# Retention and mixture-of-experts layer: layernorm 1 folded into centred weights, with x also loaded feature-major

**Profiler page.** The page is one execution under the profiler, slowest core; times in us unless marked ns, Lnnn a source line. Parts: engine busy times, 40 slices in busy tenths (PEclk is TensorE's granted clock), DMA queues, the critical chain, the costliest instruction groups (busy, mean ns, idle before and its releaser), DMA issues.

```text
span 134.8 us, 3596 instructions
## 1 busy us (share of the span) xinstructions
PE 127.9 (95%) x1359; PEld 101.0 (75%) x1359; DVE 101.7 (75%) x319; ACT 80.9 (60%) x146; POOL 44.9 (33%) x64
## 2 busy tenths in 40 slices
PE   5879899999999997999999999999999999999991
PEld 5778788989889886797686677866566665789991
DVE  3879999999989989619989732999547444359783
ACT  3349978645665469853484976369737444497240
POOL 6625499390847023309340540750020000000000
PEclk9999999999999999999999999999999999999999
DMA  3999900000000000087000003960059500000022
GB/s 104 299 373 340 328 19 0 5 5 2 5 0 5 0 5 0 24 333 275 5 0 5 0 0 123 368 219 0 5 158 377 170 2 0 0 0 2 5 78 78
DMA packets 8661, 12.53 MB, mean 93 GB/s; under 512 B 1298, under 2 KB 5676, under 8 KB 8644
## 3 DMA queue, kind: packets, MB, share of 16 engines
q1 hardware_dynamic: 7940, 11.71, 25.1%
q10 hardware_dynamic: 704, 0.59, 1.5%
HBM read 11.20 MB, written 1.10 MB: 91 GB/s over the span
## 4 chain that ended last, share of the span: by engine, by line
PE 87%; DMA 4%; ACT 4%; DVE 1%; issue 1%; ACTq 1%; DVEq 0%
PE bY L1282 18%; PE bU L1106 10%; PE bU L1108 9%; PE bU L1107 9%; PE bA L1182 6%; PE bA L1255 5%; PE bA L1150 4%; DMA W<-wqkvg 4%; PE bU L1201 4%; PE bU L1192 2%; PE bA L1176 2%; PE bU L1142 2%; PE bY L1106 1%; PE bM L1201 1%; PE bM L1227 1%; PE bM L1221 1%
## 5 line engine op out<-in xcount | busy, mean ns | idle before, releaser
L512 ACT ACTIVATE HB<-bU,UB 128x512 f32<-128x512 f32 x36 | 24.5, 687 | 23.0 <-PE bU L1108 22.5
L1282 PE MATMUL bY<-HG,DW 128*128 128x512 f32 x48 | 24.6, 594 | 0.0
L1106 PE MATMUL bU<-XH,UWH 128*128 128x512 f32 x36 | 22.9, 637 | 0.8 <-ACT HB L512 0.8
L894 DVE TENSOR_TENSOR HG<-CB,HB 128x512 f32<-128x512 f32 x24 | 16.0, 684 | 6.0 <-ACT HB L512 4.5
L358 POOL TENSOR_TENSOR RR<-SS,NHALF 128x8 f32<-128x8 f32 x8 | 13.1, 1641 | 18.9 <-DVE SS L789 18.9
L1107 PE MATMUL bU<-XL,UWH 128*128 128x512 f32 x36 | 14.2, 395 | 0.0
L1108 PE MATMUL bU<-XH,UWL 128*128 128x512 f32 x36 | 14.2, 394 | 0.0
L770 DVE TENSOR_TENSOR SC<-bA,MASK 128x512 f32<-128x512 f32 x16 | 10.2, 678 | 2.1 <-PE bA L1150 2.1
L1106 PEld LDWEIGHTS bU<-XH,UWH 128*128 128x128 f32 x36 | 6.8, 189 | 5.6 <-issue 5.3
L372 POOL TENSOR_SCALAR VE<-MV 128x2 f32<-128x2 f32 x8 | 2.4, 304 | 25.2 <-DVE MV L814 25.2
L1106 PE MATMUL bU<-WH,XH 128*128 128x256 f32 x34 | 10.5, 308 | 0.3 <-DVE XL L727 0.3
(11 more groups left out here) (175 smaller groups left out, 309.2 us busy)
## 6 DMA issues: line engine op xcount, KB each, us to landing
CB<-scratch SPq DMA_DIRECT2D x12, 512.0 KB, 6.1
ROT<-rotary_tables SPq DMA_DIRECT2D x8, 256.0 KB, 4.9
X<-x SPq DMA_DIRECT2D x7, 128.0 KB, 5.0
out<-OUT SPq DMA_DIRECT2D x7, 128.0 KB, 3.2
UW<-upw SPq DMA_DIRECT2D x1, 576.0 KB, 5.1
DW<-dnw SPq DMA_DIRECT2D x1, 576.0 KB, 4.3
W<-wqkvg ACTq DMA_DIRECT2D x1, 256.0 KB, 5.1
W<-wqkvg ACTq DMA_DIRECT2D x1, 128.0 KB, 3.1
```

The source lines that it names most:

```text
L512: act.activation(HB[:, k, :], bU[(g * (E + 1) + k) % 2][:, :], ACT.Silu, bias=UB[:, e:e + 1]).then_inc(hid.sem, 1)
L894: dve.tensor_tensor(HG[:, k % RING, :], CB[:, k - 1, :], HB[:, k, :], ALU.mult).then_inc(gated.sem, 1)
L1106: pe.matmul(out_, ah, bh, start=start, stop=False)
L1282: pe.matmul(bY[:, :], DW[:, e * P:(e + 1) * P], HB[:, 0, :] if k == 0 else HG[:, k % RING, :], start=(k == 0), stop=(k == E)).then_inc(dow ...
```

**Old kernel.**

- time, median of 3 runs (lowest to highest): 136.35 us (135.93 to 136.75)
- span of the profiled execution (no other time of its own is listed): 134.8 us
- busy: TensorE matmuls / VectorE / ScalarE / GpSimd: 127.9 / 101.7 / 80.9 / 44.9 us
- chain that ended last: TensorE / DMA / ScalarE: 87% / 4% / 4%
- DMA rate in the first five slices of 3.37 us: 104, 299, 373, 340, 328 GB/s
- expert weights UW: from issue to landing: 5.1 us
- granted TensorE clock: full in nearly all slices

**Task.**

```python
x = x + attn(layernorm(x))            # x: (2, 1024, 128), 4 heads, dk 32, dv 64
x = x + ffn(layernorm(x))             # 8 experts, top 2 of them, and a shared one

def attn(x):                          # x is the normalized input
    q, k = rotary(x @ Wq.T), rotary(x @ Wk.T)
    v, g = x @ Wv.T, x @ Wg.T
    scores = (q * dk ** -0.5) @ k.T * decay_mask
    o = scores @ v
    o_n = o * rsqrt(mean(o * o) + EPS) * g_norm_w     # per head
    return (o_n * (g * sigmoid(g))) @ Wo.T
```

**Patch.** A second copy of x with the features on partitions ("xt", arranged on the host) is loaded into a tile that aliases CB. TensorE multiplies the three weight parts with the centring matrix CEN = I - 1/128, so no mean has to be subtracted from x. The transposes, the centring and normalizing of x and their evictions are gone. ScalarE rounds xt to its high part, GpSimd subtracts it for the low part. No factor is put on q and k: gates are scaled by 1/std at eviction, values by its square, and the epsilon of the output norm is scaled with the variance. The first projection runs in unsplit fp32.

```diff
-NORM1, NORM2 = 2, 4
-FOLD = 2
+NORM2 = 4
+        XT = CB[:, 0:GROUPS, :].rearrange("r g n -> r (g n)")
+        WF = YM[:, 0:QK]
+        def early(g, p):
+            return p if g == 0 else g + 1
+        def early_tiles(j):
+            return slice(2 * j, 2 * j + 2) if j < 2 else slice((j - 1) * TILES, j * TILES)
...
# SyncE's loads
-            load_first_x(sp, 0)
-            load_x(sp, 1)
-            load_rotary(0)
-            load_x(sp, 2)
-            load_rotary(1)
+            load_xt(sp, 0)
+            load_x(sp, 0)
+            load_rotary(0)
+            load_xt(sp, 1)
+            load_rotary(1)
+            load_x(sp, 1)
+            load_xt(sp, 2)
+            load_x(sp, 2)
             load_x(sp, 3)
             sp.dma_start(CN[:, :], const).then_inc(ld_c.sem, 16)
             load_rotary(2)
             load_rotary(3)
+            load_xt(sp, 3)
             sp.dma_start(WO[:, :, :], wot).then_inc(ld_wo.sem, 16)
...
             sp.dma_start(UW[:, :], upw).then_inc(ld_up.sem, 16)
+            load_xt(sp, 4)
             for n in range(4, CHUNKS):
                 load_x(sp, n)
...
# GpSimd
+                pool.tensor_tensor(RV1[:, t], RS1[:, t], RS1[:, t], ALU.mult).then_inc(rv1.sem, 1)
+            def square_eps(g, p):
+                pool.wait_ge(ve1.sem, ve1.at(early(g, p)))
...
+                pool.tensor_scalar(SQ[:, p, :, :, DV], VE1[...], DV * EPS, None, ALU.mult).then_inc(sq_eps.sem, 1)
+            def low_x(j):
...
+                pool.wait_ge(xh1.sem, xh1.at(j))
+                pool.tensor_tensor(XL1[:, r, c], XT[:, early_cols(j)], XH1[:, r, c].bitcast(F32), ALU.subtract).then_inc(xl1.sem, 1)
...
# ScalarE
-            load_first_x(act, 1)
-            act.dma_start(W[:, 0:QK], wqkvg[:, 0:QK]).then_inc(ld_w[0].sem, 16)
-            act.dma_start(W[:, QK:], wqkvg[:, QK:]).then_inc(ld_w[1].sem, 16)
+            for i in (0, 2, 1):
+                act.dma_start(W[:, W_PART[i]], wqkvg[:, W_PART[i]]).then_inc(ld_w[i].sem, 16)
-            def x1_norm(g, p):
...
+            def x1_hi(j):
+                act.wait_ge(ld_xt[j].sem, 16)
+                if j > 2:
+                    for done in (qk, g_ps, v_ps):
+                        act.wait_ge(done.sem, done.at(j - 3, 1))
+                act.copy(XH1[...], XT[:, early_cols(j)]).then_inc(xh1.sem, 1)
...
# values: one copy of 512 columns became two scaled ones of 256 in groups 1 to 3; gates the same with RS1
+                act.wait_ge(rv1.sem, rv1.at(early(g, p)))
+                for b in range(2):
+                    last = act.activation(V[...], place("proj_v", g, p)[:, b * HV:(b + 1) * HV], ACT.Identity,
+                                          scale=RV1[...])
...
# VectorE: center1, x1_bias, x1_lo and the RS1 forms of rotary and rotate are gone
+            def full_w():
+                dve.wait_ge(w_ps[0].sem, 1)
+                dve.tensor_copy(WF, bA[:, 0, 0:QK]).then_inc(w_full.sem, 1)
+            full_w()
+            low_w(0)
             stats1(0, 0)
+            low_w(2)
+            rotary(0, 0)
+            low_w(1)
...
# TensorE: all eight x1_t pairs are gone
+            def centre(i):
+                pe.wait_ge(ld_w[i].sem, 16)
+                pe.matmul(bA[:, i, 0:QK], CEN[:, :], W[:, W_PART[i]], start=True, stop=True).then_inc(w_ps[i].sem, 1)
+            def project_whole(g, p, dst, done):
+                pe.wait_ge(ld_xt[early(g, p)].sem, 16)
+                pe.wait_ge(w_full.sem, 1)
+                for b in range(2):
+                    t = 2 * pair(g, p) + b
+                    last = pe.matmul(dst[:, b * QK:(b + 1) * QK], XT[:, t * P:(t + 1) * P], WF, start=True, stop=True)
+                last.then_inc(done.sem, 1)
...
+            keep_busy(5)
+            centre(0)
+            centre(2)
             proj_qk(0, 0)
+            centre(1)
+            proj_qk(0, 1)
             proj_g(0, 0)
-            after(xl1, 0, 1)
             proj_g(0, 1)
-            proj_qk(0, 1)
-            after(rparts, 0, 0)
             proj_v(0, 0)
```

More of the change, by code:

```diff
@@ L193, in retention_moe_kernel @@
         ld_x = [sig(f"ld_x{n}") for n in range(CHUNKS)]
+        ld_xt = [sig(f"ld_xt{n}") for n in range(GROUPS + 1)]
         ld_rot = [sig(f"ld_rot{n}") for n in range(CHUNKS)]
-        ld_w = [sig(f"ld_w{i}") for i in range(2)]
+        ld_w = [sig(f"ld_w{i}") for i in range(3)]
         ld_c, ld_wo, ld_gn, ld_up, ld_ub, ld_dn, ld_db, ld_gw = (
             sig(n) for n in ("ld_c", "ld_wo", "ld_gn", "ld_up", "ld_ub", "ld_dn", "ld_db", "ld_gw"))
-        db_zero, idn_zero, idn, mask_fill, mask, nhalf, s_zero, sq_eps, cx_zero, cx_set = (
-            sig(n) for n in ("db_zero", "idn_zero", "idn", "mask_fill", "mask", "nhalf", "s_zero", "sq_eps", "cx_zero", "cx_set"))
-        w_hi, w_lo = sig("w_hi"), [sig(f"w_lo{i}") for i in range(2)]
+        db_zero, cen_fill, cen, idn_zero, idn, mask_fill, mask, nhalf, s_zero, cx_zero, cx_set = (
+            sig(n) for n in ("db_zero", "cen_fill", "cen", "idn_zero", "idn", "mask_fill", "mask", "nhalf", "s_zero", "cx_zero", "cx_set"))
+        w_ps, w_hi, w_lo = ([sig(f"{n}{i}") for i in range(3)] for n in ("w_ps", "w_hi", "w_lo"))
+        w_full = sig("w_full")
         w_ex_hi, gw_lo, uw_lo, wog, db_hi, db_lo = (
             sig(n) for n in ("w_ex_hi", "gw_lo", "uw_lo", "wog", "db_hi", "db_lo"))
-        bn1, mv1, ve1, rs1, nm1, xn1, t1, xh1, xl1 = (
-            sig(n, 2) for n in ("bn1", "mv1", "ve1", "rs1", "nm1", "xn1", "t1", "xh1", "xl1"))
+        bn1, mv1, sq_eps = (sig(n, 2) for n in ("bn1", "mv1", "sq_eps"))
+        ve1, rs1, rv1, xh1, xl1 = (sig(n) for n in ("ve1", "rs1", "rv1", "xh1", "xl1"))
         qk, v_ps, g_ps, rparts, rot, v_sb, sg, t2, qkt = (
@@ L247, in expert, with early_cols, ring_cols @@
             return E if k == 0 else k - 1
+        def early(g, p):
+            return p if g == 0 else g + 1
+        def early_tiles(j):
+            return slice(2 * j, 2 * j + 2) if j < 2 else slice((j - 1) * TILES, j * TILES)
+        def early_cols(j):
+            t = early_tiles(j)
+            return slice(t.start * P, t.stop * P)
+        def ring_cols(j):
+            return (slice(0, 2 * P), slice(2 * P, 4 * P), slice(0, GC), slice(0, GC), slice(0, GC))[j]
+        W_PART = (slice(0, QK), slice(QK, QK + HV), slice(QK + HV, QK + 2 * HV))
         def tiles(g, p):
@@ L335, in _ @@
             pool.memset(NHALF[:, :], -0.5).then_inc(nhalf.sem, 1)
+            pool.memset(CEN[:, :], -1.0 / P).then_inc(cen_fill.sem, 1)
+            pool.wait_ge(cen_fill.sem, 1)
+            pool.affine_select(out=CEN[:, :], in_=CEN[:, :], compare_op=ALU.not_equal, fill=1.0 - 1.0 / P, base=0,
+                               pattern=[[-1, P]], channel_multiplier=1).then_inc(cen.sem, 1)
             pool.memset(IDN[:, :], 0.0).then_inc(idn_zero.sem, 1)
@@ L346, in _, with rstd1 @@
                                pattern=[[0, H], [1, P]], channel_multiplier=-1).then_inc(mask.sem, 1)
-            def rstd1(g, p):
-                t = tiles(g, p)
-                pool.wait_ge(mv1.sem, mv1.at(g, p))
+            def rstd1(j):
+                t = early_tiles(j)
+                n = t.stop - t.start
+                pool.wait_ge(mv1.sem, t.stop // 2)
                 pool.tensor_scalar(VE1[:, t], MV1[:, t, 1], EPS, None, ALU.add).then_inc(ve1.sem, 1)
-                pool.wait_ge(ve1.sem, ve1.at(g, p))
-                pool.tensor_tensor(RS1[:, t], VE1[:, t], NHALF[:, 0:2], ALU.pow).then_inc(rs1.sem, 1)
+                pool.wait_ge(ve1.sem, ve1.at(j))
+                pool.tensor_tensor(RS1[:, t], VE1[:, t], NHALF[:, 0:n], ALU.pow).then_inc(rs1.sem, 1)
+                pool.wait_ge(rs1.sem, rs1.at(j))
+                pool.tensor_tensor(RV1[:, t], RS1[:, t], RS1[:, t], ALU.mult).then_inc(rv1.sem, 1)
+            def square_eps(g, p):
+                pool.wait_ge(ve1.sem, ve1.at(early(g, p)))
+                if g:
+                    pool.wait_ge(ss.sem, ss.at(g - 1, p))
+                pool.tensor_scalar(SQ[:, p, :, :, DV], VE1[:, tiles(g, p)].unsqueeze(1).to_broadcast([P, H, 2]), DV * EPS, None,
+                                   ALU.mult).then_inc(sq_eps.sem, 1)
+            def low_x(j):
+                c = ring_cols(j)
+                r = 0 if j < 2 else (j - 1) % 2
+                pool.wait_ge(xh1.sem, xh1.at(j))
+                pool.tensor_tensor(XL1[:, r, c], XT[:, early_cols(j)], XH1[:, r, c].bitcast(F32), ALU.subtract).then_inc(xl1.sem, 1)
             def rms(g, p):
@@ L395, in rotate @@
                                    RB[:, p].rearrange("r b n -> r (b n)"), ALU.add).then_inc(rot.sem, 1)
[L397 to L400, removed]
+            low_x(0)
+            low_x(1)
+            rstd1(0)
+            rstd1(1)
+            square_eps(0, 0)
+            square_eps(0, 1)
+            low_x(2)
+            rstd1(2)
             fold_norm()
             low_experts()
-            rstd1(2, 0)
-            rstd1(2, 1)
             rms(0, 0)
             normalize_out(0, 0)
```

(118 more changed lines are left out.)

66 lines of the change are left out of this document (19 added, 47 removed), and 4 rows, old and new, of the table PLACE.

**Predicted.** Up to about 50 us the attention stages were to set the pace, with TensorE and VectorE full. Gains of 1.3 us (start), 1.5 us (TensorE) and 1.2 us (VectorE) sum to 4.0 us: 132.3 us, range 129.8 to 135.3 us.

**Outcome.** The edit cost 3.2% of the run time.

The changed kernel takes 140.73 us (140.25 to 141.26, four runs) against 136.47 us for the kernel before: a ratio of 1.032, with a 95% interval of 1.029 to 1.035. It is 3.2% slower. The profiled execution took 140.87 us and has a span of 139.1 us, 4.3 us more than before.

What follows compares the result with a forecast made beforehand.

Steps and rivals of the forecast that it cites:

- The start: At the start, the first rotary step begins near 6.3 us instead of 9.13: 2.8 us, of which 1.3 us lasts.
- The waits on GpSimd and ScalarE: GpSimd gains five subtractions, about 1.2 us for 512 columns; the chain they delay was said to have some slack.
- ScalarE's split evictions: On ScalarE, evictions done in split form were said to be paid for by the removed normalisations.
- The steady stretch: In the attention stages, 1.5 us gained from TensorE's removed transposes and 1.2 us from VectorE's stalls that end.
- The late expert weights: Expert weights land near 14 us, ScalarE wants them near 11.5; the wait takes back about 1.5 us of the start's 2.8.
- The strongest way to the other side: Late expert weights and biases hold ScalarE, GpSimd's subtractions delay transposed outputs: 137.5 us; chance of being slower 0.07.

**Why the prediction was wrong.**

The forecast was 132.3 us, a gain of 4 us. The kernel takes 140.7 us, a loss of 4.3 us.

**The main cause.** The whole loss arises in the first 60 us, where every engine works off one fixed order. The change took work from TensorE and VectorE there and gained at most 0.5 us by it, and it made the next steps wait longer. Three parts of the loss were priced. First, ScalarE's cast of x, GpSimd's low part and 1/std, and the projection and eviction that hang on them, form one chain that runs late: the values of the third pair are evicted at 19.16 us instead of 16.18, and the masking of the second pair's scores starts 3.4 us late (25.63 against 22.25 us). With 1/std computed earlier and by pairs and with two more filler products at the start, all work kept, the kernel took 139.4 us instead of 140.7. Second, two long GpSimd subtractions stretch additions on VectorE: with both narrowed to 16 columns it took 139.2 us alone, and 138.2 us on top of the first repair. Third, evictions in two halves: with values and gates of two groups evicted whole, without the factor, it took 136.9 us, against 136.3 us before the change in the same job. The second and third edits leave out work that the kernel needs, so they give prices and are no repairs. Singly, the two fillers gave 0.3 us, the earlier 1/std 0.9 us and the narrowing 1.5 us, and the three together 2.5 us, so the parts nearly add up and none of them alone is the loss.

**The start: a term of 2.8 us that measured 0.7 us.** The prediction said that the first rotary step would start near 6.3 us instead of 9.13, with the first weight part 0.45 us earlier than at 4.4 us and about 2 us for centring, eviction and the unsplit projection. (These terms add up to 6.0 us, not 6.3.) It started at 8.46 us. The weight part didn't come earlier: the centring waited for it until 4.62 us. From there it took 3.8 us, not 2: the first four passes of the centring took 2.07 us and the projection's four passes 1.94 us. With seven filler products instead of five, and no gap of 0.51 us before the centring, the same passes took 1.03 and 1.10 us in one profile, but 2.9 to 3.3 us together in three others, and in one with five fillers 2.74 us. TensorE works slowly at first and changes pace at a moment that differs between executions. The profile's clock column says 1.00 throughout, so only the passes' durations show it. With the fillers alone the gain was no more than 0.3 us (140.4 us), since 1/std came next.

**The waits on GpSimd and ScalarE: taken as slack that wasn't there.** The prediction said that the chain that GpSimd's new subtractions delay "has some slack". Their size was right (1.27 us for 512 columns, forecast 1.2 us). The slack was not there in group 1. The low part waits for a 512-column cast instead of one of 256, and 1/std of four tiles stood behind it: ScalarE waited 1.91 us to evict the third pair's values, until 0.6 us after their product had ended, when the square of 1/std came. The gates of the second pair had waited 1.23 us for 1/std before that. Before the change, no value or gate beyond the second pair needed 1/std at its eviction. What was missed is that folding a norm into the evictions moves 1/std from the side of the inputs, where it is early, to a place in ScalarE's order where everything behind it waits. With 1/std brought forward alone the kernel took 139.8 us. With the low parts of three groups done by VectorE as well it took 140.0 us, no gain, so the place of 1/std mattered more than GpSimd's load.

**Collisions, not in the sum at all.** Two rotary additions on VectorE, with both inputs in SBUF, took 2.41 and 1.80 us instead of 0.68 beside GpSimd subtractions of 2.65 and 1.27 us. Narrowing these two subtractions brought the additions back to 0.69 us and the kernel to 139.2 us; behind the repaired start it was worth 1.1 us (139.4 to 138.2 us). A part of this may be GpSimd's own shorter order behind the second subtraction, which no run separates.

**ScalarE's split evictions, called paid for.** On average they were: ScalarE's busy time fell by 2 us. But the removed normalisations lay ahead of 50 us, and two evictions of values lie between 50 and 58 us, where ScalarE sets the pace around two table loads. There each takes 0.84 us instead of 0.59, and the step from the fifth to the sixth pair takes 12.12 us instead of 11.55. With whole evictions it took 11.68 us.

**The steady stretch: 1.5 and 1.2 us forecast, at most 0.5 us found.** TensorE and VectorE were both called full, and work taken from either was counted as time. From the masking of the second pair to that of the fifth the kernel before needs 21.5 us and the changed one 21.9 us; with early 1/std, longer filler and narrowed subtractions it needs 21.0 us, although four subtractions and two bias products, 2.0 us of VectorE's work, are gone there. In the changed kernel VectorE waits for ScalarE's squares and for 1/std of the second norm (0.33 us each). What sets this pace is open: it may be the round trip of scores, mask, output, squares and gate through one set of PSUM banks, which is argued from the order, or TensorE itself, whose matmuls are listed as busy for 21.47 of 21.47 us before and for 20.96 of 20.99 us with the edits. No run tested either.

**The late expert weights: right in size, not in force.** They were forecast to land near 14 us; issued at 9.02 us and 5.5 us under way, they landed at 14.5 us. The forecast took 1.5 us off for a wait from 11.5 to 14 us, which is 2.5 us by its own numbers; in fact ScalarE came to them only at 16.09 us and didn't wait. A wait (1.06 us) appeared in one profile only, with the start repaired and the subtractions narrowed.

The range of 129.8 to 135.3 us failed through the terms above. The strongest way to the other side, at 137.5 us, named the late loads and GpSimd's wide subtractions between the norm steps. The late expert weights cost nothing. GpSimd was indeed busy for 9.44 of 10 us from 30 to 40 us instead of 4.81, but the third pair's mask to the fifth's takes 14.2 us in both kernels: what GpSimd cost, it cost ahead of that, through the late chain and the stretched additions.

What is left of the 4.3 us: 0.6 us (1.007, 1.004 to 1.011) stays with all edits in. It is not traced. Four of that kernel's ten runs had a mean granted clock of 0.984 to 0.986, none of the kernel before was under 0.996; but the six at 0.998 or more took 136.8 us, so this is 0.1 us of it.

**What to carry to other kernels.**

Where two engines are both near 100% busy and each follows a fixed order, removed work can be worth nothing: 2.0 us less work on VectorE gave at most 0.5 us here. Look for what each moved step now waits for, and at which width. A factor folded into an eviction must be ready when the eviction's turn comes, so compute it in the same units as the evictions and ahead of bulk work on its engine. Test edits singly and together: 0.3, 0.9 and 1.5 us singly and 2.5 us together told that the loss had several parts, each with its own price. And compare medians only at like granted clocks, where a difference is small: one that looked like 1.3 us was 0.6 to 0.9 us.

**What the hardware showed that was not expected.**

An addition on VectorE with both inputs in SBUF and an instruction on GpSimd shut each other out. The addition took 2.41 us beside a GpSimd subtraction of 2.65 us, and ended 0.55 us after it, which is nearly its own duration; masking a pair's scores, with one input in PSUM, kept its 1.25 us beside such a subtraction in the kernel before (15.46 to 18.14 us). It goes the other way too: GpSimd's power on two columns took 1.25 us instead of 0.71 beside such an addition. The Trainium skill, page "SBUF — State Buffer", section "SBUF: two separate sides", says that a VectorE instruction with two SBUF inputs and a GpSimd instruction that reads SBUF share an exclusive lock, held for the whole instruction; by that rule, the three traces agree.

TensorE's first passes ran at half the pace of later ones without a sign in the clock column (1.00), up to about 5 us in one profile and past 8 us in another. After a standstill later in the kernel the column did show it: 0.59 over 5 us after 2.99 us with only the order changed, and 0.50 for 3 us after 1.41 us with 1/std early and seven fillers.
